# The last pass of a software pipeline written out by itself, its stencil products moved from GpSimd to VectorE

### Which function is being tuned?

```python
# L2: the batch's own expert out of eight (I = 1024)
h = gelu(x @ Wi_b + bi_b)                      # exact gelu
r = h @ Wo_b + bo_b + x
mu, var = mean(r), mean((r - mu) ** 2)         # over the last axis
f = (r - mu) * rsqrt(var + 1e-12) * g_b + be_b
# L3: one explicit step of a stencil equation; axis 1 is rows, axis 2 columns
Af, Bf = A_grid * f, B_grid * f
df = -(grad(Af[0], 1) + grad(Af[1], 2))
df += 0.5 * (grad2(Bf[0], 1) + grad2(Bf[1], 2)
             + grad(grad(Bf[2], 2), 1) + grad(grad(Bf[2], 1), 2))
out = maximum(f + df * dt, 0)
```

### What was edited?

The last unrolled iteration is taken out of `program` (one iteration fewer) and replaced by functions of its own, called right after it on each engine. In them, the four expert hidden parts go to four banks and the two output halves to two banks of their own; all products run on VectorE; the stencil matmuls take the f32 tiles as they are, the second-derivative ones ahead of the first-derivative ones; and the norm is applied as two fused passes. `edges` is divided in two functions that it calls in turn. Semaphore lines are left out.

```diff
+        def tensor_end(pe):
+            pe.wait_ge(ex1_loaded, 16)
+            pe.wait_ge(x3T_ready, 1)
+            pe.wait_ge(stencil_read, 1)
+            for j, dst in enumerate((G[0], G[2], G[1], ST[0])):
+                hidden_part(pe, dst, w_ex1, x3T, j).then_inc(ex1_done, 1)
...
+            for r in range(CH):
+                output_part(pe, ST[1 + r], w_ex2, r, 0)
+            pe.wait_ge(ex_hidden_ready, 3)
+            for r in range(CH):
+                output_part(pe, ST[1 + r], w_ex2, r, 1).then_inc(ex2_done, 1)
+            for n, (ready, m, t) in enumerate(((end_second, secondT, prod[:, 2, :, :]), (end_first, firstT, diff[:, 0, :, :]))):
+                pe.wait_ge(ready, 1)
+                for r in range(CH):
+                    for k in range(CH):
+                        last = pe.matmul(end_rows[r], m[:, k, r * P:(r + 1) * P].bitcast(f32), t[:, k, :], start=n == 0 and k == 0, stop=n == 1 and k == CH - 1)
+            last.then_inc(stencil_done, 1)
...
+        def vector_end(dve, b):
...
+            for r in range(CH):
+                dve.wait_ge(ex2_done, r + 1)
+                dve.tensor_tensor(out=y[:, r, :], in0=ST[1 + r][:, r, :], in1=x3_bias[:, r, :], op=ALU.add)
+                dve.drain()
+                dve.bn_stats(out=statB6[:, 2, r, :], in_=y[:, r, :])
...
+            dve.tensor_scalar(varB[:, 2, :], statB2[:, 2, :, 1], 1e-12, None, ALU.add).then_inc(var5_ready, 1)
+            for r in range(CH):
+                dve.scalar_tensor_tensor(out=y[:, r, :], in0=y[:, r, :], scalar=statB2[:, 2, r, 0:1], in1=ex_rows[:, 1, :], op0=ALU.subtract, op1=ALU.mult)
+            dve.drain()
+            dve.wait_ge(rstd5_ready, 1)
+            for r in range(CH):
+                dve.scalar_tensor_tensor(out=f[:, r, :], in0=y[:, r, :], scalar=rstdB[:, 2, r:r + 1], in1=ex_rows[:, 2, :], op0=ALU.mult, op1=ALU.add)
+            dve.drain()
+            product(dve, 2, K_SECOND).then_inc(end_second, 1)
+            product(dve, 0, K_MIXED)
+            product(dve, 1, K_ROW)
+            edge_products(dve)
+            dve.drain()
+            dve.tensor_tensor(out=diff[:, 0, :, 1:DIM - 1], in0=prod[:, 0, :, 2:DIM], in1=prod[:, 0, :, 0:DIM - 2], op=ALU.subtract)
+            edge_sums(dve)
+            dve.drain()
+            dve.tensor_tensor(out=diff[:, 0, :, :], in0=diff[:, 0, :, :], in1=prod[:, 1, :, :], op=ALU.subtract).then_inc(end_first, 1)
+            for dst, k in ((gate, K_RIGHT), (half_w, K_LEFT), (h1, K_MIDDLE)):
+                dve.tensor_tensor(out=dst[:, :, :], in0=coef[:, k, :, :], in1=f[:, :, :], op=ALU.mult)
+            dve.drain()
+            dve.tensor_tensor(out=diff[:, 1, :, 1:DIM - 1], in0=gate[:, :, 2:DIM], in1=half_w[:, :, 0:DIM - 2], op=ALU.add)
+            dve.drain()
+            dve.tensor_tensor(out=diff[:, 1, :, :], in0=diff[:, 1, :, :], in1=h1[:, :, :], op=ALU.subtract)
+            dve.drain()
+            dve.scalar_tensor_tensor(out=field[:, :, :], in0=diff[:, 1, :, :], scalar=dt[:, 0:1], in1=f[:, :, :], op0=ALU.mult, op1=ALU.add)
...
+            dve.wait_ge(stencil_done, 1)
+            for r in range(CH):
+                dve.scalar_tensor_tensor(out=res[:, r, :], in0=end_rows[r], scalar=dt[:, 0:1], in1=field[:, r, :], op0=ALU.mult, op1=ALU.add)
+            dve.drain()
+            dve.tensor_scalar(res[:, :, :], res[:, :, :], 0.0, None, ALU.max).then_inc(res_ready, 1)
+
+        def pool_end(pool):
...
+            add_row(pool, x3_bias, x3, ex_rows[:, 0:1, :]).then_inc(x3_bias_ready, 1)
+            pool.wait_ge(var5_ready, 1)
+            rsqrt(pool, varB[:, 2, :], rstdB[:, 2, :], CH).then_inc(rstd5_ready, 1)
...
+        end_rows = [G[0][:, 0, :], G[1][:, 1, :]]
...
-            for i in range(BATCHES, BATCHES + STAGES - 1):
+            for i in range(BATCHES, BATCHES + STAGES - 2):
                 body(eng, *stages(i))
```

More of the change, by code:

```diff
@@ L147, in build_program @@
         consts_made = sem("consts_made")
+        end_first, end_second = sem("end_first"), sem("end_second")
         act1_ready, act2_ready, attnT_ready, bias_free0 = sem("act1_ready"), sem("act2_ready"), sem("attnT_ready"), sem("bias_free0")
@@ L375, in spread_inverse, with edge_products @@
             return last
-        def edges(dve):
+        def edge_products(dve):
             for a in range(2):
@@ L381, in edges, with edge_sums @@
                     lo = (DIM - 4) * side_
-                    dve.tensor_tensor(out=edge[:, a, :, side_, :], in0=f[:, :, lo:lo + 4], in1=edge_coef[:, a, :, side_, :], op=ALU.mult)
-            dve.drain()
+                    last = dve.tensor_tensor(out=edge[:, a, :, side_, :], in0=f[:, :, lo:lo + 4], in1=edge_coef[:, a, :, side_, :], op=ALU.mult)
+            return last
+        def edge_sums(dve):
             dst = diff[:, :, :, :].rearrange("p a c n -> p (a c) n")[:, :, 0:DIM:DIM - 1]
             return dve.tensor_reduce(out=dst, in_=edge[:, :, :, :, :].rearrange("p a c s j -> p (a c) s j"), axis=AX.X, op=ALU.add)
+        def edges(dve):
+            edge_products(dve)
+            dve.drain()
+            return edge_sums(dve)
         def rsqrt(pool, var, rstd, n):
@@ L1163, in pool_body @@
                 mask_bias(pool, 11).then_inc(bias_masked, 1)
+        def tensor_end(pe):
[4 more added lines that the diff above has]
+                hidden_part(pe, dst, w_ex1, x3T, j).then_inc(ex1_done, 1)
+            pe.wait_ge(ex_hidden_ready, 1)
+            pe.wait_ge(ex2_loaded, 16)
+            for r in range(CH):
[9 more added lines that the diff above has]
+            last.then_inc(stencil_done, 1)
@@ new lines, in scalar_end @@
+        def scalar_end(act):
+            act.wait_ge(x3T_done, 1)
+            act.activation(x3T[:, :, :], G[0][:, :, :], ACT.Copy).then_inc(x3T_ready, 1)
+            act.wait_ge(ex_cols_loaded, 16)
+            for j, src in enumerate((G[0], G[2], G[1], ST[0])):
+                act.wait_ge(ex1_done, j + 1)
+                last = gelu(act, src, ACT.Gelu, ex_cols, j)
+                if j:
+                    last.then_inc(ex_hidden_ready, 1)
+        def vector_end(dve, b):
+            dve.tensor_copy(dt[:, :], dt_all[:, bass.ds(b, 1)])
+            dve.wait_ge(x3_bias_ready, 1)
+            for r in range(CH):
[5 more added lines that the diff above has]
+            for r in range(CH):
+                dve.bn_aggr(out=statB2[:, 2, r, :], in_=statB6[:, 2, r, :])
+            dve.drain()
[10 more added lines that the diff above has]
+            product(dve, 1, K_ROW)
+            edge_products(dve)
+            dve.drain()
[7 more added lines that the diff above has]
+            dve.tensor_tensor(out=diff[:, 1, :, 1:DIM - 1], in0=gate[:, :, 2:DIM], in1=half_w[:, :, 0:DIM - 2], op=ALU.add)
+            dve.drain()
+            dve.tensor_tensor(out=diff[:, 1, :, :], in0=diff[:, 1, :, :], in1=h1[:, :, :], op=ALU.subtract)
+            dve.drain()
+            dve.scalar_tensor_tensor(out=field[:, :, :], in0=diff[:, 1, :, :], scalar=dt[:, 0:1], in1=f[:, :, :], op0=ALU.mult, op1=ALU.add)
+            dve.drain()
+            dve.wait_ge(stored, 16)
+            settle(dve, stored, 16)
+            dve.wait_ge(stencil_done, 1)
+            for r in range(CH):
+                dve.scalar_tensor_tensor(out=res[:, r, :], in0=end_rows[r], scalar=dt[:, 0:1], in1=field[:, r, :], op0=ALU.mult, op1=ALU.add)
+            dve.drain()
+            dve.tensor_scalar(res[:, :, :], res[:, :, :], 0.0, None, ALU.max).then_inc(res_ready, 1)
@@ new lines, in pool_end, with sync_end @@
+        def pool_end(pool):
+            pool.wait_ge(ex_rows_loaded, 16)
+            pool.wait_ge(x3_for_bias, 1)
+            add_row(pool, x3_bias, x3, ex_rows[:, 0:1, :]).then_inc(x3_bias_ready, 1)
+            pool.wait_ge(var5_ready, 1)
+            rsqrt(pool, varB[:, 2, :], rstdB[:, 2, :], CH).then_inc(rstd5_ready, 1)
+        def sync_end(sp, b):
+            sp.wait_ge(res_ready, 1)
+            sp.dma_start(out[bass.ds(b, 1), :, :].rearrange("a (c p) n -> p (a c) n", p=P), res[:, :, :]).then_inc(stored, 16)
@@ L1208, in _ @@
                 program(sp, sync_body, {0: experts_may_load})
+                sync_end(sp, BATCHES - 1)
                 sp.wait_ge(stored, 16)
@@ L1225, in _ @@
                 program(pool, pool_body, {})
+                pool_end(pool)
             @block.vector
@@ L1315, in _ @@
                 program(dve, vector_body, {0: coefficients})
+                vector_end(dve, BATCHES - 1)
             @block.scalar
@@ L1341, in _ @@
                 program(act, scalar_body, {0: stencils})
+                scalar_end(act)
             @block.tensor
@@ L1385, in _ @@
                 program(pe, tensor_body, {0: late_weights, 1: stencils_made})
+                tensor_end(pe)
 def columns(v):
```

### Where does the old version spend its time?

The page is one execution under the profiler, slowest core; times in us unless marked ns, Lnnn a source line. Parts: engine busy times, 40 slices in busy tenths (PEclk is TensorE's granted clock), DMA queues, the critical chain, the costliest instruction groups (busy, mean ns, idle before and its releaser), DMA issues.

```text
span 2050.3 us, 42793 instructions
## 1 busy us (share of the span) xinstructions
PE 1932.4 (94%) x13144; PEld 1590.1 (78%) x13144; DVE 1422.6 (69%) x4517; ACT 1416.1 (69%) x3717; POOL 1462.9 (71%) x1194
## 2 busy tenths in 40 slices
PE   4699999999999999999999999999999999999985
PEld 4478888878888888888887887888878788788764
DVE  3776777777677767777777766876777777676542
ACT  1477767776777777776777677677777677767761
POOL 0556777787777788777778777778877777887763
PEclk9799999999999999999999999999999999999998
DMA  6243333333233433334333323343332433333330
GB/s 202 94 144 110 115 127 139 127 123 134 88 145 119 147 122 121 123 104 138 128 127 132 125 99 134 119 147 127 120 124 98 142 124 128 136 120 103 120 116 11
DMA packets 113031, 251.28 MB, mean 123 GB/s; under 512 B 19426, under 2 KB 83170, under 8 KB 96610
## 3 DMA queue, kind: packets, MB, share of 16 engines
q1 hardware_dynamic: 109506, 246.64, 34.6%
q10 hardware_dynamic: 3488, 4.19, 0.6%
HBM read 242.42 MB, written 8.39 MB: 122 GB/s over the span
## 4 chain that ended last, share of the span: by engine, by line
POOL 40%; issue 29%; POOLq 26%; PE 2%; DVE 2%; DVEq 1%; DMA 0%; ACT 0%; SPq 0%
POOL bias L394 23%; POOL x_bias L400 4%; POOLq L1132 3%; POOL rstdB L389 3%; POOLq L1155 3%; POOL x L400 3%; POOL y L1104 3%; POOLq L1157 2%; POOLq L1159 2%; POOLq L1114 2%; POOLq L1116 2%; POOLq L1108 2%; POOL prod L397 2%; POOLq L1141 2%; POOLq L1112 2%
## 5 line engine op out<-in xcount | busy, mean ns | idle before, releaser
L394 POOL TENSOR_TENSOR bias<-mask_far,bias 128x512 f32<-128x512 f32 x512 | 694.3, 1376 | 28.6 <-POOLq L176 22.8
L289 ACT ACTIVATE probs<-probs,neg_max 128x256 f32<-128x256 f32 x1024 | 509.1, 498 | 229.1 <-DVE neg_max L352 226.9
L352 DVE CUSTOM_DVE_ANT_0 probs<-ST,bias 128x256 f32<-128x256 f32 x1024 | 382.5, 418 | 159.2 <-PE ST L236 152.9
L200 PE MATMUL ST<-ident,probs 128*128 128x128 f32 x2048 | 277.9, 274 | 2.9 <-ACT probs L289 2.9
L397 POOL TENSOR_TENSOR prod<-coef,y 128x512 f32<-128x512 f32 x192 | 252.9, 1317 | 28.6 <-issue 10.4
L200 PEld LDWEIGHTS ST<-ident,probs 128*128 128x128 f32 x2048 | 243.3, 142 | 33.8 <-ACT probs L289 5.2
L228 PE MATMUL G<-w_ff,hidden 128*128 128x256 f32 x1024 | 241.3, 385 | 0.0
L222 PE MATMUL G<-hT,w_ex 128*128 128x256 f32 x1024 | 236.7, 379 | 0.8 <-ACT hT L659 0.8
L222 PE MATMUL G<-hT,w_ff 128*128 128x256 f32 x1024 | 231.0, 384 | 5.6 <-ACT hT L282 1.1
L228 PE MATMUL G<-w_ex,hidden 128*128 128x256 f32 x1024 | 234.6, 382 | 0.0
L222 PEld LDWEIGHTS G<-hT,w_ff 128*128 128x128 f32 x1024 | 193.0, 191 | 38.4 <-ACT hT L282 13.2
(11 more groups left out here) (168 smaller groups left out, 3589.5 us busy)
## 6 DMA issues: line engine op xcount, KB each, us to landing
bias<-in_fside SPq DMA_DIRECT2D x128, 1024.0 KB, 4.9
w_ex<-in_L_cond_Wi SPq DMA_DIRECT2D x32, 1024.0 KB, 6.6
w_ex<-in_L_cond_Wo SPq DMA_DIRECT2D x32, 1024.0 KB, 8.5
ex_rows<-in_ex_rows SPq DMA_DIRECT2D x32, 384.0 KB, 4.5
xT<-in_xT SPq DMA_DIRECT2D x32, 256.0 KB, 2.7
x<-in_x SPq DMA_DIRECT2D x32, 256.0 KB, 2.7
out<-res SPq DMA_DIRECT2D x32, 256.0 KB, 2.2
w_ff<-in_L_cond_W ACTq DMA_DIRECT2D x2, 1024.0 KB, 11.4
```

The lines of the kernel that those rows point to most:

```text
L200: last = pe.transpose(dst[:, c, r * P:(r + 1) * P], src[:, r, c * P:(c + 1) * P], ident[:, :])
L289: return act.activation(p, p, ACT.Exp, scale=-1.0, bias=neg_max[:, h % 2, r, h:h + 1], accum_out=denom[:, r, column(h):column(h) + 1])
L352: return dve.tensor_tensor_reduce(out=probs[:, h % RING, r, :], in0=ST[h % HEADS_PER_GROUP][:, r, :], in1=bias[:, h // HEADS_PER_GROUP % B ...
L394: return pool.tensor_tensor(out=t, in0=mask_far[:, :, :], in1=t, op=ALU.subtract)
```

### What were the times without the change?

| | before |
|---|---|
| time, median of 3 | 2053.85 us |
| the profiled execution's own time / its span | 2052.13 us / 2050.3 us |
| PE, DVE, ACT, POOL busy | 94%, 69%, 69%, 71% |
| PE, DVE, ACT, POOL busy, 2007.00 to 2024.50 | 16.64, 3.59, 5.13, 1.29 us |
| PE, DVE, ACT, POOL busy, 2024.50 to 2050.30 | 3.56, 7.59, 1.26, 16.05 us |
| granted TensorE clock in these two stretches | 1.00, 0.65 |

### What did the forecast say?

The prediction took the serial chain after the last expert matmul to bound the kernel's end: 13.1 us against 23.3, with 0.5 taken back, a net gain of 9.7, so 2044.2 us, range 2042.8 to 2046.0.

### What happened to the run time?

New time over old: 0.9953, so close to no change.

The changed kernel takes 2044.13 us (median of 6 runs, 2042.24 to 2045.26) against 2053.65 us for the kernel before (median of 6, 2052.26 to 2055.2): ratio 0.9953, 95% interval 0.9941 to 0.9966, faster by 9.5 us, a small gain but clear of the noise. The profiled execution took 2044.48 us, its span is 2042.6 us.

A forecast was written before the change was run, and what follows sets the result against it.

The forecast's parts named there:

- all at 1.27: Stencil passes before the change: GpSimd's products and differences were put at 1.27 us each.
- 3.3 us after the last expert matmul: Norm after the last expert matmul: statistics and variance 1.5, power beside centring 0.8, second affine step 1.0; field after about 3.3 us.
- the last four take 3.4 us: End of the stencil: four f32 matmuls at the expected low clock take some 3.4 us, just hidden beside VectorE's passes.
- The 0.5 us taken back: Start of the last expert matmuls: they wait for the earlier result's read and start 0.5 us later.
- 13.1 us: Whole new chain from the last expert matmul through the clamp: 13.1 us against 23.3.
- 1.5 to the variance: After the last expert matmul: add and statistics of the second half alone, then variance, 1.5 us.
- 3.9 from the field to the release of the last matmuls: After the field: three products, edges and two differences release the first-derivative matmuls 3.9 us later.
- 4.4 from there to VectorE's last three-operand pass: After that release: VectorE's three products, two sums and one three-operand pass take 4.4 us.
- 1.5 for combining and clamp: End of the chain: combining in two halves, and the clamp, take 1.5 us.
- The rival that would have left under 3 us of gain: VectorE's eleven full passes at twice 0.69 bring back some 7 us, kernel near 2051; chance of within 0.2%: 0.05.

### Why was the prediction right?

**The main cause is the engine of the stencil passes.** After the last expert matmul nothing runs beside the last batch, and the kernel before spent 13.2 of its 23.3 us there in ten stencil passes on GpSimd, one behind the other: eight of 128 x 512 elements at 1.26 us or more, two of 128 x 508 at 1.03 and 1.08 (the prediction put all at 1.27, which did not enter its sum). VectorE does such a pass in 0.69 us and starts the next 0.60 after the last. With only these passes put back on GpSimd the changed kernel took 2049.77 us in place of 2044.13 (ratios to the kernel before 0.9978 and 0.9953), and the stretch from the expert's input add to the clamp 36.17 us in place of 30.72: 5.45 us of the 9.73 that the change saves there (40.45 before).

**The norm is the second part.** I had put the field, the normalised batch that the stencil works on, 3.3 us after the last expert matmul; it came after 3.38. The centring now runs beside the power on GpSimd, and the second affine step follows on VectorE. With the gain and shift put back on GpSimd the stretch was 33.40 us, 2.68 longer.

**The operand split is worth a microsecond, not the gain.** The kernel before split each f32 operand of the stencil matmuls into two single-pass parts; the change multiplies the f32 tiles as they are. The prediction let the f32 matmuls hide beside VectorE's last passes, and said the low clock would make the last four take 3.4 us. They took 2.65, at a mean granted clock of 0.74 (between the low level of 0.5 and the full 1.0), and ended 1.46 us before VectorE was done. That term was over-sized and did no harm, because it was hidden. The margin hangs on the clock: in other runs a group of four such matmuls took 3.78 us at 0.50 throughout, and two such groups behind each other would have ended at 2030.89 + 2 x 3.78 = 2038.45, some 0.3 after VectorE (an estimate; no run had it). Putting the split back in the changed kernel cost 1.21 us, two VectorE passes. Dropping it alone in the kernel before left the time where it was (2053.2 us, ratio 0.9995, 0.9985 to 1.0004): GpSimd's last difference still set the end, and the stretch was 0.60 us shorter.

**The order of the products is not the main cause either.** The changed kernel forms the second-derivative product first and has fewer waits between passes. With that kept and the passes on GpSimd, the time between field and combining was 13.70 us; it was 15.63 before and 8.25 after the change. So order, fewer waits and f32 matmuls together are worth at most 1.93 of these 7.38 us, 0.72 of which the f32 matmuls gave alone in the kernel before; order and waits were not tested apart.

**The 0.5 us taken back came as predicted, and the separate banks paid for it.** The wait for the earlier result's read now stands ahead of all the expert matmuls; they start 3.64 us after the input add, 3.08 before. The separate banks let the first half's statistics run beside the second half's matmuls, so the variance comes 1.52 us after the last matmul and not 2.12. With the banks and the wait as before the stretch was 30.82 us: the two cancel.

**The sum.** From the last expert matmul to the clamp I had 13.1 us; it is 2039.71 - 2026.69 = 13.02 (before 23.3). Step by step: 1.5 to the variance, measured 1.52; 3.9 from the field to the release of the last matmuls, measured 3.91; 4.4 from there to VectorE's last three-operand pass, measured 4.16; 1.5 for combining and clamp, measured 1.57. The rival that would have left under 3 us of gain, VectorE at twice 0.69 per pass, did not come about: with GpSimd idle its passes kept 0.68 to 0.69. Predicted were 2044.2 us, 2044.13 were measured. That they agree to a tenth is luck: the six runs spread from 2042.24 to 2045.26, and the errors of the added terms, up to 0.24 us, cancel. That every step on the path came within 0.3 us of its forecast is the mechanism.

With the passes on GpSimd the other parts already save 40.45 - 36.17 = 4.28 us: 2.44 in the norm and 1.93 between field and combining, with the banks' two effects and 0.12 more for combining in halves and the clamp nearly cancelling. The engine of the passes gives the other 5.45. What a part is worth depends on the rest: leaving the split out saved 0.60 us with the passes on GpSimd and 1.21 with them on VectorE, so costs of parts undone one at a time need not add up to the whole.

The two profiled spans differ by less, 2050.3 - 2042.6 = 7.7 us. Code that the change does not touch took longer in the second one: the input add of the last batch starts at 2008.99 and not at 2007.28, 1.71 us later (1.4 of them are told below), and 0.32 more pass between the clamp and the end of the span.

### What carries over to other kernels?

Work given to a slow engine to keep the fast ones free was the wrong choice where this pipeline drains and nothing else runs: there it paid to write the last pass out by itself and to put its serial chain on the engine with the shortest pass. Whether the split between the engines is right in the steady state was not tested. Price such a change from the durations that the same shapes take in the kernel with the neighbour engine quiet, and count how many passes stand one behind the other. Matmuls that are slower but need no preparation cost nothing here while the elementwise chain beside them was longer (they ended 1.46 us ahead of it), and dropping the preparation alone gained only 0.60 us while GpSimd's chain ended at almost the same time.

### What did the runs show of the hardware?

**VectorE and GpSimd got in each other's way where both ran passes with two operands in SBUF, the on-chip memory.** Four VectorE passes of 8 columns took 0.39 us with GpSimd idle and 2.58 us beside GpSimd's products in the run with the stencil passes on GpSimd. There only VectorE paid: GpSimd's three products took 3.73 us, and its next three, with VectorE idle, 3.72 (2036.50 to 2040.22). In the kernel before both paid: three GpSimd products took 4.33 us with a VectorE subtraction (and a ScalarE copy) beside them and 4.07 with the split left out, and the subtractions took 1.27 and 1.10 us in place of 0.69. The Trainium skill, "SBUF — State Buffer", section "Who interferes with whom", says that a VectorE instruction with two SBUF inputs contends with a GpSimd instruction that reads SBUF; these numbers agree. The Trainium skill, "GPSIMD Engine Reference", in its introduction, calls VectorE roughly twice as fast at ordinary elementwise arithmetic; here it is 1.26 to 0.69, 1.8 times.

**The same matmuls after the same idle time differ from profile to profile by 1.5 us.** Ahead of the last pass TensorE sits idle 3.75 us, does four transposes, and then the 32 records of a hidden layer. Timeline of TensorE in the kernel before:

```profile
1989.93 0.66 PE L200 MATMUL G<-ident,xn 128*128 128x128 f32 x4 [3.75 <-DVE xn L347]
1991.70 8.63 PE L222 MATMUL G<-hT,w_ff 128*128 128x256 f32 x32 [1.11 <-ACT hT L282]
```

and in the changed kernel, whose code is the same here:

```profile
1990.23 0.66 PE L201 MATMUL G<-ident,xn 128*128 128x128 f32 x4 [3.75 <-DVE xn L348]
1992.00 10.04 PE L223 MATMUL G<-hT,w_ff 128*128 128x256 f32 x32 [1.11 <-ACT hT L283]
```

The stretches around it in the kernel before (the granted clock stands last but two):

```profile
1991.00:1995.00 4.00, 3.30 (x9) 2.72 (x10) 0.00 (x0) 1.93 (x3) 3.70 (x4) 0.57 0.86 303
1995.00:2000.00 5.00, 5.00 (x25) 4.41 (x24) 1.31 (x1) 3.04 (x7) 4.56 (x4) 1.00 0.01 4
```

and in the changed kernel:

```profile
1991.00:1995.00 4.00, 3.00 (x7) 2.46 (x8) 0.00 (x0) 2.23 (x3) 3.70 (x4) 0.50 0.98 347
1995.00:2000.00 5.00, 5.00 (x18) 4.11 (x18) 0.98 (x1) 2.19 (x5) 4.56 (x4) 0.72 0.00 0
```

The granted clock was 0.57 from 1991 to 1995 and 1.00 from 1995 to 2000 in the first, 0.50 and 0.72 in the second: it came back to its upper level (1.00, 2.4 GHz) from the lower one (0.50, 1.2 GHz) later, near 1994.7 in the first and near 1997.8 in the second. Over the seven profiles, one of each kernel, the layer took 8.63 to 10.15 us; what decides it is not settled here. So a gain of a few microseconds in a stretch like this is read from the stretch itself, with several runs for the total, and not from two spans.
